# TensorE's program written out for all eight superblocks, in place of a loop over six of them

**Profile.** The page is one execution under the profiler, slowest core; times in us unless marked ns, Lnnn a source line. Parts: engine busy times, 40 slices in busy tenths (PEclk is TensorE's granted clock), DMA queues, the critical chain, the costliest instruction groups (busy, mean ns, idle before and its releaser), DMA issues.

```text
span 875.7 us, 17540 instructions
## 1 busy us (share of the span) xinstructions
PE 770.8 (88%) x6560; PEld 733.4 (84%) x6560; DVE 348.2 (40%) x502; ACT 304.9 (35%) x491; POOL 558.7 (64%) x564
## 2 busy tenths in 40 slices
PE   0018588999998999989998999989998999999998
PEld 0018577998997999989997999979997999999987
DVE  2106233454543444434543444444543444454420
ACT  2022333333432444333433434333433434342322
POOL 6777777777777777777777777777777773000000
PEclk9988698999998999989998999999998999999999
DMA  8245444547463555537373546537463554343300
GB/s 256 48 36 127 74 103 111 91 106 107 104 104 78 82 121 88 115 75 107 100 103 90 75 120 97 111 78 104 102 99 96 75 118 96 100 92 86 92 2 1
DMA packets 125407, 82.51 MB, mean 94 GB/s; under 512 B 85675, under 2 KB 94899, under 8 KB 125173
## 3 DMA queue, kind: packets, MB, share of 16 engines
q1 hardware_dynamic: 41348, 66.39, 25.5%
q10 hardware_dynamic: 66048, 10.23, 11.8%
q0 software_dynamic: 17920, 4.62, 9.3%
HBM read 19.15 MB, written 5.12 MB: 28 GB/s over the span
## 4 chain that ended last, share of the span: by engine, by line
PE 74%; POOL 16%; issue 7%; ACT 1%; DMA 1%; DVE 0%; ACTq 0%; DVEq 0%
PE cin_ps L623 39%; POOL emb L339 16%; PE cin_ps L650 15%; PE mom_ps L638 8%; PE turn_bank L664 3%; PE turn_bank L673 3%; PE turn_bank L601 3%; PE turn_bank L609 2%; PE turn_bank L680 1%; PE mom_ps L761 0%; PE turn_bank L665 0%; DMA ids_sb<-in_ids 0%; ACT rows L364 0%; DMA emb<-in_tbl,ids_sb 0%; ACT x_sb L394 0%
## 5 line engine op out<-in xcount | busy, mean ns | idle before, releaser
L339 POOL DMA_INDIRECT emb<-in_tbl,ids_sb x560 | 558.5, 997 | 173.8 <-issue 170.3
L623 PE MATMUL cin_ps<-w_sb,pairs 117*128 117x128 f32 (+1 forms) x3584 | 474.1, 281 | 31.9 <-issue 14.2
L623 PEld LDWEIGHTS cin_ps<-w_sb,pairs 117*128 117x128 f32 (+1 forms) x3584 | 441.6, 196 | 41.1 <-issue 32.3
L530 DVE TENSOR_TENSOR pairs<-cols,slots 117x512 f32<-117x512 f32 (+1 forms) x256 | 176.9, 691 | 337.3 <-PE cin_ps L623 259.5
L650 PE MATMUL cin_ps<-moments,w_sb 128*128 128x128 f32 x1248 | 194.2, 279 | 0.0
L530 DVE TENSOR_TENSOR pairs<-slots 117x512 f32<-117x512 f32 x192 | 133.5, 696 | 135.1 <-PE cin_ps L623 129.2
L650 PEld LDWEIGHTS cin_ps<-moments,w_sb 128*128 128x128 f32 x1248 | 164.6, 192 | 7.9 <-issue 7.9
L400 ACT COPY moments<-mom_ps 128x640 f32<-128x640 f32 x128 | 82.3, 695 | 196.6 <-PE mom_ps L638 191.8
L638 PE MATMUL mom_ps<-diag,x_sb 64*128 64x160 f32 x1024 | 88.0, 312 | 5.4 <-ACT x_sb L394 5.4
L601 PE MATMUL turn_bank<-ident_sb,rows 128*117 128x128 f32 x244 | 39.5, 287 | 53.7 <-ACT rows L364 50.7
L638 PEld LDWEIGHTS mom_ps<-diag,x_sb 64*128 64x128 f32 x1024 | 72.4, 189 | 13.4 <-ACT x_sb L394 4.9
(11 more groups left out here) (49 smaller groups left out, 159.2 us busy)
## 6 DMA issues: line engine op xcount, KB each, us to landing
slots<-cols SPq DMA_DIRECT2D x704, 78.0 KB
emb<-in_tbl,ids_sb POOLq DMA_INDIRECT x560
turned_rows<-rows ACTq DMA_DIRECT2D x16, 312.0 KB
x0t<-turned_rows ACTq DMA_DIRECT2D x16, 312.0 KB
wide_ids<-in_looked_ids SPq DMA_DIRECT2D x16, 256.0 KB, 3.7
w_sb<-in_w SPq DMA_DIRECT2D x1, 2496.0 KB, 16.3
moments<-in_pair_w SPq DMA_DIRECT2D x1, 819.0 KB
top1a_sb<-in_w_top1a SPq DMA_DIRECT2D x1, 512.0 KB, 15.4
```

What stands on the lines that cost most here:

```text
L339: pool.indirect_dma_start(out=emb[:, s % 2, t, f * DIM:(f + 1) * DIM], out_offset=None, in_=tables[f], in_offset=bass.IndirectOffsetOnAxis ...
L530: nc.vector.tensor_tensor(pairs[:r, nk % PAIR_BUFS, :], slot[a][:r], slot[b][:r], ALU.mult).then_inc(pairs_done, 1)
L623: last = mm(cin1_ps[k % 2][:, j * OUT:(j + 1) * OUT], pairs[:r, (GROUPS * k + g) % PAIR_BUFS, j * P:(j + 1) * P], w0_sb[:r, g, :], start=( ...
```

**Starting point.**

- median of 3 runs: 877.5 us (876.58 to 880.39)
- the profiled execution: its time, its span: 877.61 us, 875.7 us
- busy TensorE matmuls, weight loads: 770.8 us (88%), 733.4 us (84%)
- busy VectorE, ScalarE, GpSimd: 348.2 us (40%), 304.9 us (35%), 558.7 us (64%)
- chain that ended last: TensorE 74%, GpSimd 16%, issue 7%
- granted TensorE clock, mean over the span: 0.963
- granted clock 263.7 to 273.7, 273.7 to 278.7, 278.7 to 283.7, 283.7 to 293.7 us: 1.00, 0.76, 0.56, 1.00

**Reference program.**

```python
e = jnp.stack([tbl_0[ids[:, 0]], ..., tbl_38[ids[:, 38]]], axis=1)    # 2048 x 39 x 16

def _cin(inputs, weights):                       # weights W0 (39*39 x 128), W1 (39*128 x 128)
    X0 = inputs
    Xi = inputs
    res = []
    for W in weights:
        mi = Xi.shape[1]
        z = jnp.einsum('bmd,bnd->bdmn', X0, Xi)
        z = z.reshape(z.shape[0], z.shape[1], M0 * mi)
        Xi = jnp.einsum('bdp,po->bod', z, W)
        res.append(Xi)
    res = jnp.concatenate(res, axis=1)
    return jnp.sum(res, axis=-1)

z = _cin(e, [W0, W1])
h = jnp.concatenate([z, dense_ctx], axis=1)      # 2048 x (256 + 16)
h = jnp.maximum(h @ W_top1 + b_top1, 0.0)        # 512
h = jnp.maximum(h @ W_top2 + b_top2, 0.0)        # 256
y = h @ W_top3
```

**Change tried.** TensorE's program calls the function `superblock` eight times with Python integers; the loop of the hardware and its register are gone from this engine. `over_superblocks` still serves SyncE, and the loops of ScalarE and VectorE (`over_pairs`) stay. The work in each superblock, its order and its semaphore waits stay as they are, with constants where the register's value stood.

```diff
@@ -734,7 +734,8 @@
 
                     at_least(pe, y_done, s)
 
-            over_superblocks(pe, superblock)
+            for s in range(N_SUPER):
+                superblock(s)
             c = N_SUPER * CHUNKS - 1
             sum_moments(c, CHUNKS - 1, BATCH // TILE - 1)
```

**Forecast.** TensorE was taken to set the pace. Five places giving back 3.55 + 2.9, near 6.4 us each, made 877.5 - 32 = 845; 1 to 2 us for gathers and other jumps gave 846 us, 8 in 10 between 841 and 857.

**Effect.** New time over old: 0.9658, so faster.

The written-out program takes 847.22 us (median of 6 runs, 845.73 to 848.99) against 876.54 us before (median of 6 runs, 876.16 to 880.39). The ratio is 0.9658, 95% interval 0.9639 to 0.9678. The profiled execution took 846.92 us, with a span of 845.1 us.

A forecast was written before the change was run, and what follows sets the result against it.

The forecast's parts named there:

- The gaps: TensorE's idle time at five jumps back of its superblock loop, about 3.55 us each, would vanish when written out.
- The clock's share: Matmuls after each TensorE gap run slowly at granted clock 0.56; about 2.9 us more regained at each of five places.
- The allowance for what the gaps had hidden: Late gathers making ScalarE wait, and jumps of ScalarE and VectorE, would keep 1 to 2 us of the gain.
- Small readings: TensorE's matmuls busy over 96 of each 100 us from about 100 us on; 98.9 us per superblock before the change.
- The way to slower: TensorE's never-repeating program stalls within superblocks for instructions brought by DMA: 77 us added against 32, 922 us; slower 0.03.

**Why the prediction was right.**

The forecast was 846 us and the time is 847.22 us. The mechanism was right, one term of the sum was somewhat too large, and one that pulled the other way did not come from where it was expected.

**The main cause.** TensorE's loop jumped back five times over a whole superblock of code. At each jump it stood still for 3.38 to 3.69 us (17.73 us in all), and in each of these gaps one packet of instructions started. That it brought the code at the jump's target is the author's reading of the runs. The granted clock was 1.00 in the 10 us ahead of the first gap and low behind each of the five (0.56, 0.66, 0.67, 0.68 and 0.63 over the 5 us that begin about 1.5 us after TensorE resumes), and the work there took longer, by 12.8 us in all. Written out, there is no jump, and both are gone: five superblocks take 465.45 us in place of 495.99.

Four measurements show it. In the kernel before, each of the five gaps holds the start of one packet of instructions. With the loop, its registers and its jumps kept and only the target announced ahead of the jump, no packet of that queue came for the five turns, the profile shows 0.2 us of idle time, and the kernel took 849.12 us in place of 877.37. Five jumps back over a few instructions, added to the written-out program, left gaps of 1.3 us together. A loop with two long jumps in place of five took 859.81 us, 6.3 us above the written-out kernel for each jump, and its superblocks without a jump took the same 93.09 us as written out, so register values in place of constants cost nothing. The packet itself takes 0.9 to 1.4 us of the 3.55 us; what fills the rest of the gap stays open.

So the long jump of the kernel before comes with 3.55 us of idle time on average and one packet, the near one with 0.21 to 0.40 us and none.

**The gaps.** The prediction put five gaps of 3.55 us on the path that sets the end, though the waits showed only four without a releaser. This was right. The fifth had been put down to a copy of ScalarE and was 3.54 us long.

**The clock's share.** The prediction took 2.9 us for each jump from the first of them. This term was too large: five superblocks became 30.54 us shorter, which leaves 2.56 us for each jump beside its gap. The first jump was the dearest (6.60 us with its gap), the fourth the cheapest (5.40 us): behind it the sixteen matmuls took 2.59 us, behind the first 3.75 us. One place was read and five were priced by it. The mechanism itself was right: with the program written out and a pause of 7.9 us put in where each jump had been, the same matmuls took 3.76 us behind the first pause, at a granted clock of 0.53 from 283 to 288 us, and each pause cost 2.55 us more than its own length. The clock was 1.00 from 263 to 273 us, ahead of that pause, 0.50 in its last 4 us and 1.00 again from 288 us.

**The allowance for what the gaps had hidden.** The prediction put 1 to 2 us on gathers that come too late and on the loops of ScalarE and VectorE. In its causes this step failed: from 200 to 822 us TensorE now has no idle time at all, and no run prices a jump of ScalarE or VectorE by itself. ScalarE did wait for the gathers of four more tiles, for up to 4.62 us, as gathers for a superblock take 90.7 us and TensorE now needs 93.09. None of these waits reached TensorE; I take it that ScalarE asks for a tile's rows some time before TensorE needs its next copy. The wait of 8.12 us before and 9.59 us after, at 192 us, did show in TensorE, with 0.96 and 2.34 us, as the prediction had said of such a wait, but it lies ahead of the first jump, and both kernels reach that at the same time (271.61 and 271.54 us). The five gaps and five clock terms of the prediction add up to 32.25 us against 30.54 in the traces, and the allowance happened to make up for most of that difference. That the total is off by only 1.2 us is in part luck.

**Small readings.** The prediction had TensorE busy over 96 of each 100 us from about 100 us on. It is 93.9 from 130 to 230 us, and over 96 only after that. It took 98.9 us for a superblock; the five that end in a jump take 99.2 us on average. Neither changes the sum.

**The way to slower.** The prediction's rival was that a program which never repeats would stall inside the superblocks, up to 922 us. It did not: TensorE's instructions did come in by a DMA queue, in 52 packets (0.85 MB), fewer than the 65 of the looped kernel, and no idle time without a releaser is left. The loop had not saved any bringing-in: from 255 to 740 us, over its turns, it moved 44 packets where the written-out program moved 34.

**What to carry to other kernels.**

Where an engine that sets the pace runs a loop with a long body, look for equal idle pieces "issue" one turn apart, and count the slow clock behind each of them on TensorE (2.56 us a jump here, with the overlap lost at it). Look in the timeline too, as some pieces may bear another engine's name, and see whether each holds a packet of the queue of instructions, as a wait for a copy can be called "issue" as well (39.5 us in all in the run with the pauses). Price the clock's share by the length of several turns and not by one place. Here writing the program out gave all of it back (30.54 us), and announcing the target of the jump ahead of time gave nearly as much (28.7 us over the same five superblocks) with three superblocks of code in place of eight. Before counting on it, see whether the next limit is far enough away: here the gathers need 90.7 us for a superblock and TensorE now 93.09, so little more than this was to be had from TensorE's side.

**What the runs showed of the hardware.**

- With the jump announced, the instruction queue moved 20 packets (0.33 MB), where the looped kernel moved 65 (1.06 MB) and the written-out one 52 (0.85 MB), and from 255 to 740 us it moved none. Eight superblocks in 52 packets are 6.5 packets each, and three superblocks of distinct code would be 19.5, an estimate from that count. By it the body's code was brought in once for all six turns; without the announcement the same loop moved 44 packets from 255 to 740 us. Why the announcement makes this difference is not shown, and no run tried a longer body with it.
- The announced jump over a superblock cost 0.36 us, a loop of two turns over a few instructions 0.50 us, each by the length of the superblock around it. The idle time in the profile shows less (0.2 us in all for five announced jumps): the rest lies in longer rows of matmuls.
- The price of a long jump grew little with its length: gaps of 3.38 to 3.69 us over one superblock, 3.92 and 4.13 us over two.
- The slow stretch costs the same behind a short pause and a longer one: 2.56 us on average behind 3.55 us of idle time, 2.55 us behind 7.9 us.
